# A selective-scan stage: sum over states by accumulated transposes, softplus parts summed on TensorE, one more state's input product on GpSimd, B's rows loaded ahead

**Profiler page.** One profiled execution on the slowest core, in us unless ns is written; L12 is line 12 of the kernel. 1 busy time (PEld: TensorE's weight loads), 2 busy tenths in 40 slices (PEclk: granted clock), 3 DMA queues, 4 the chain that ended last, 5 costly groups with the idle time before them and its releaser, 6 DMA issues. The chain is left out here.

```text
span 3177.5 us, 35887 instructions
## 1 busy us (share of the span) xinstructions
PE 2281.9 (72%) x8112; PEld 1232.9 (39%) x8112; DVE 2219.4 (70%) x3852; ACT 1600.4 (50%) x2391; POOL 2415.4 (76%) x1525
## 2 busy tenths in 40 slices
PE   2218999058888888788887888888878622279990
PEld 2116777013333333333333333333333211157770
DVE  6432221639999999999999999999999776412224
ACT  2213332266666667666666776666667243223330
POOL 3664666339999999999999999999989657746661
PEclk9999999569989999899999999999999855589995
DMA  9614443724554545555455455554544441034435
GB/s 299 210 32 120 104 115 88 207 84 149 175 158 157 166 153 171 156 149 176 154 164 164 152 173 155 157 169 150 167 158 154 138 123 60 22 84 112 111 94 165
DMA packets 402289, 452.53 MB, mean 142 GB/s; under 512 B 47588, under 2 KB 253088, under 8 KB 399968
## 3 DMA queue, kind: packets, MB, share of 16 engines
q1 hardware_dynamic: 361632, 420.75, 44.0%
q0 software_dynamic: 30720, 24.63, 2.9%
q10 hardware_dynamic: 9856, 6.29, 0.6%
HBM read 375.18 MB, written 88.83 MB: 146 GB/s over the span
## 5 line engine op out<-in xcount | busy, mean ns | idle before, releaser
L1491 POOL TENSOR_TENSOR Hst<-Hst,Cb 128x1024 f32<-128x1024 f32 x512 | 1197.8, 2360 | 115.3 <-DVE Hst L1409 114.6
L1591 PE MATMUL Y_a<-Hst,ident 128*128 128x512 f32 x2048 | 977.2, 620 | 61.2 <-POOL Hst L1491 60.9
L1409 DVE TENSOR_TENSOR_SCAN Hst<-dA,DBX 128x512 f32<-128x512 f32 x832 | 964.6, 1200 | 0.0
L1591 PEld LDWEIGHTS Y_a<-Hst,ident 128*128 128x128 f32 x2048 | 391.9, 199 | 605.8 <-issue 445.0
L1403 DVE TENSOR_TENSOR DBX<-DTX,Bb 128x512 f32<-128x512 f32 x832 | 529.4, 682 | 95.3 <-DMA Bb<-bc_rows 89.7
L790 POOL DMA_INDIRECT y_rows<-ye,rows_out x320 | 393.3, 1229 | 259.1 <-DVE ye L764 178.8
L1329 ACT ACTIVATE dA<-dt,lt 128x511 f32<-128x511 f32 x832 | 532.9, 709 | 35.7 <-DVE dt L1370 21.0
L735 ACT ACTIVATE hT<-H,b 128x615 f32<-128x615 f32 x256 | 198.0, 774 | 385.7 <-PE H L715 381.5
L572 POOL DMA_INDIRECT xe_slots<-xn,sidx x256 | 257.9, 1008 | 150.1 <-issue 82.1
L700 PE MATMUL Y<-w,hT 128*128 128x128 f32 (+1 forms) x2560 | 318.0, 276 | 2.1 <-DVE ye L764 2.1
L715 PE MATMUL H<-xeT,w 128*128 128x512 f32 (+1 forms) x1024 | 309.5, 436 | 8.4 <-ACT hT L735 6.4
(11 more groups left out here) (150 smaller groups left out, 2402.3 us busy)
## 6 DMA issues: line engine op xcount, KB each, us to landing
Cb<-bc_rows SPq DMA_DIRECT2D x512, 256.0 KB, 3.4
Bb<-bc_rows SPq DMA_DIRECT2D x416, 256.0 KB, 3.6
w<-in_w SPq DMA_DIRECT2D x128, 256.0 KB, 3.7
Bs<-bc_rows SPq DMA_DIRECT2D x96, 256.0 KB, 4.8
xe_slots<-empty SPq DMA_DIRECT2D x10, 1983.4 KB, 23.5
xe<-xe_slots SPq DMA_DIRECT2D x64, 258.0 KB
yk<-y_rows SPq DMA_DIRECT2D x32, 512.0 KB, 6.1
y_rows<-zeros SPq DMA_DIRECT2D x8, 1024.0 KB, 12.5
```

The source lines that it names most:

```text
L1409: v_.tensor_tensor_scan(H[:, n % RH, h, :], dA[:, m % RA, h, :], DBX[:, h, :], 0.0, ALU.mult, ALU.add).then_inc(scanned, 1)
L1491: g_.tensor_tensor(H[:, n % RH], H[:, n % RH], Cb[:, s, :].unsqueeze(1).to_broadcast([P, EH, L]), ALU.mult).then_inc(h_times_c, 1)
L1591: ins = mm(Y[:, h, :], ident[:], H[:, n % RH, h, :], start=False, stop=(n == NST - 1))
```

**Timings so far.**

| | us |
|---|---|
| time, median of 3 runs | 3174.15 (3170.36 to 3180.48) |
| time of the profiled execution | 3179.22 |
| its span in the trace | 3177.5 |
| GpSimd (POOL) busy | 2415.4 (76%) |
| TensorE matmul (PE) busy | 2281.9 (72%) |
| VectorE (DVE) busy | 2219.4 (70%) |
| ScalarE (ACT) busy | 1600.4 (50%) |
| TensorE weight load (PEld) busy | 1232.9 (39%) |

**Reference program.**

```
xz = h @ in_w.T;  xc, z = split(xz)              # 256 channels each
xc = silu(causal_conv4(xc) + cb)
dt, B, C = split(xc @ xp_w.T)                    # 8, 16 and 16 columns
dt = softplus(dt @ dtp_w.T + dtp_b)
dA = exp(dt[..., None] * A);  dBu = (dt * xc)[..., None] * B      # 16 states
state_t = dA_t * state_(t-1) + dBu_t             # the scan over time
y = sum over the states of (state * C) + xc * D
out = (y * silu(z)) @ out_w.T                    # then added to the residual
```

**Modification.** The sum over the states is made by eight 128x128 transposes per state that accumulate in Y, which now has time in the partitions; z is projected in that layout, the gated y is transposed back in HB and evicted by ScalarE ahead of the output projection. The two GpSimd operations of lost_part become six products with the identity on TensorE, the logarithm goes to SBUF, and u1 is made as 1 - w1p. BY_POOL has four states instead of three. The sync engine loads B's rows three states ahead, over the unit's end, and the next unit's rows for GpSimd as well. The places of many pieces change.

```diff
-    STATS_AT, AGGR_AT, GATE_AT, SUM_AT = -9, -8, 3, 12
-    SCALARS_AT, LOST_AT, DTX_AT = -9, 9, 12
-    NORM_AT, HT_AT, SILU_X_AT, SILU_Z_AT, RESIDUAL_AT, DBL_AT, PARTS_AT, EXP_AT, LN_AT, DTX_COPY_AT = -2, 1, 8, 10, 13, 10, 13, 13, 13, 18
-    XT_AT, CONV0_AT, CONV1_AT, Z0_AT, Z1_AT, PROJECT_AT, XPROJ_AT, DTPROJ_AT = -5, -4, -4, -3, -1, 1, 0, 2
-    BY_POOL = (4, 8, 13)
-    PRODUCT_AT = {15: 4, 21: 8, 18: 13}
-    POWERS_AT = {26: 4, 29: 8, 31: 13}
-    RB, RC, RA, RH = 4, 4, 8, 8
+    STATS_AT, AGGR_AT, GATE_AT, SUM_AT = -10, -7, 2, 13
+    SCALARS_AT, DTX_AT = -6, 13
+    NORM_AT, HT_AT, SILU_X_AT, SILU_Z_AT, RESIDUAL_AT, DBL_AT, PARTS_AT, EXP_AT, LN_AT, DTX_COPY_AT = -3, 0, 4, 9, 10, 11, 12, 12, 14, 17
+    XT_AT, CONV0_AT, CONV1_AT, Z0_AT, Z1_AT, PROJECT_AT, XPROJ_AT, DTPROJ_AT, PARTS_SUM_AT = -6, -4, -4, -1, 0, 3, 4, 5, 9
+    YT_AT, YT_COPY_AT = 3, 9
+    BY_POOL = (3, 7, 10, 14)
+    PRODUCT_AT = {14: 3, 16: 7, 21: 10, 19: 14}
+    POWERS_AT = {21: 3, 26: 7, 28: 10, 31: 14}
+    RB, RC, RA, RH, B_AHEAD = 4, 4, 8, 8, 3
...
+    WHOLE = NN - NN % RB
+    B_SLOT = [m % RB if m < WHOLE else RB + m - WHOLE for m in range(NN)]
+    B_TURN = [B_SLOT[:m].count(B_SLOT[m]) for m in range(NN)]
+    B_TURNS = [B_SLOT.count(B_SLOT[m]) for m in range(NN)]
+    B_HELD = [max(k for k in range(NN + m) if B_SLOT[k % NN] == B_SLOT[m]) for m in range(NN)]
+    NB = RB + NN % RB
...
+                def load_for_pool(v, q):
+                    own_wait(sp, spare_s, bc_stored, 16 * v + 16)
+                    if NP:
+                        own_wait(sp, spare_s, ds_made, NP * v)
+                    for i, n in enumerate(BY_POOL):
+                        sp.dma_start(Bs[:, i, :], bc_dram[q, n].partition_broadcast(P)).then_inc(Bs_loaded[i], 16)
+                def load_b(v, q, m):
+                    s = B_SLOT[m]
+                    sp.wait_ge(dbu, EH * (NN * v + B_HELD[m] + 1))
+                    sp.dma_start(Bb[:, s, :], bc_dram[q, NORM[m]].partition_broadcast(P)).then_inc(B_loaded[s], 16)
                 def body(u, par, layer):
-                    own_wait(sp, spare_s, bc_stored, 16 * u + 16)
-                    for i, n in enumerate(BY_POOL):
-                        own_wait(sp, spare_s, ds_made, NP * u)
-                        sp.dma_start(Bs[:, i, :], bc_dram[par, n].partition_broadcast(P)).then_inc(Bs_loaded[i], 16)
                     for n in range(NST):
-                        if n in NORM:
-                            m = NORM.index(n)
-                            s = m % RB
-                            sp.wait_ge(dbu, EH * (NN * u + held_by(m, RB) + 1))
-                            sp.dma_start(Bb[:, s, :], bc_dram[par, n].partition_broadcast(P)
-                                         ).then_inc(B_loaded[s], 16)
+                        if n + B_AHEAD < NST:
+                            if n + B_AHEAD in NORM:
+                                load_b(u, par, NORM.index(n + B_AHEAD))
+                        elif exists(u + 1):
+                            if n + B_AHEAD == NST:
+                                load_for_pool(u + 1, 1 - par)
+                            if n + B_AHEAD - NST in NORM:
+                                load_b(u + 1, 1 - par, NORM.index(n + B_AHEAD - NST))
...
+                def evict_ybT(v):
+                    for h in range(EH):
+                        act.wait_ge(ybT_made, EH * v + h + 1)
+                        nc.scalar.copy(ybT[:, h, :], HB[:, h, :]).then_inc(ybT_ready, 1)
...
+                    nc.scalar.activation(u1[:], w1p[:], ACT.Identity, bias=1.0, scale=-1.0).then_inc(u1_ready, 1)
                 def softplus_log(v):
-                    act.wait_ge(w_ready, v + 1)
-                    nc.scalar.activation(HB[:], w1p[:], ACT.Ln).then_inc(ln_done, 1)
+                    act.wait_ge(u1_ready, v + 1)
+                    nc.scalar.activation(w1p[:], w1p[:], ACT.Ln).then_inc(ln_done, 1)
...
+                    own_wait(dve, spare_d, parts_summed, v + 1)
                     if over(v, 2):
                         own_wait(dve, spare_d, dA_ready, NN * (v - 1))
                         if NP:
                             own_wait(dve, spare_d, powers_ready, EH * NP * (v - 1))
                     dve.wait_ge(ln_done, v + 1)
-                    v_.scalar_tensor_tensor(dt[:, q], HB[:], neg_ln_one[:, 0:1], rel[:], ALU.add, ALU.add
+                    v_.scalar_tensor_tensor(dt[:, q], HB[:], neg_ln_one[:, 0:1], w1p[:], ALU.add, ALU.add
...
-                def lost_part(v):
-                    own_wait(pool, spare_p, u1_ready, v + 1)
-                    g_.tensor_tensor(u1[:], ux[:], u1[:], ALU.subtract).then_inc(lost_ready, 1)
-                    pool.wait_ge(lost_ready, v + 1)
-                    g_.tensor_tensor(rel[:], rel[:], u1[:], ALU.add).then_inc(rel_ready, 1)
...
+                    for t in range(2):
+                        o = DC - 1 + (2 * h + t) * P
+                        ins = mm(HB[:, 1 - h, t * DI:(t + 1) * DI], hT[:, o:o + P], W[:, w, OZ:OZ + DI],
+                                 start=True, stop=True)
+                    ins.then_inc(z_made, 1)
...
+                def sum_parts(v):
+                    pe.wait_ge(parts_ready, EH * v + EH)
+                    pe.wait_ge(u1_ready, v + 1)
+                    for h in range(EH):
+                        mm(HB[:, h, :], ident[:], rel[:, h, :], start=True, stop=False)
+                        mm(HB[:, h, :], ident[:], ux[:, h, :], start=False, stop=False)
+                        ins = mm(HB[:, h, :], ident[:], u1[:, h, :], start=False, stop=True)
+                    ins.then_inc(parts_summed, 1)
+                def transpose_y(v):
+                    pe.wait_ge(yb_ready, v + 1)
+                    for h in range(EH):
+                        for t in range(CT):
+                            ins = nc.tensor.transpose(HB[:, h, t * P:(t + 1) * P], yb[:, t, h * P:(h + 1) * P], ident[:])
+                        ins.then_inc(ybT_made, 1)
                 def project_out(v, w):
+                    pe.wait_ge(ybT_ready, EH * v + EH)
...
-                    for h in range(EH):
-                        o = ODG + h * P
-                        mm(Y[:, h, :], late[:, layer, o:o + P], xc[:, par, h, :], start=True, stop=False)
+                    for t in range(CT):
+                        for h in range(EH):
+                            o = ODG + h * P
+                            mm(Y[:, t, h * P:(h + 1) * P], xc[:, par, h, t * P:(t + 1) * P], late[:, layer, o:o + P],
+                               start=(t % 2 == 0 and h == 0), stop=False)
                     for n in range(NST):
                         pe.wait_ge(h_times_c, RC + NST * u + n + 1)
-                        for h in range(EH):
-                            ins = mm(Y[:, h, :], ident[:], H[:, n % RH, h, :], start=False, stop=(n == NST - 1))
+                        for t in range(CT):
+                            for h in range(EH):
+                                ins = mm(Y[:, t, h * P:(h + 1) * P], H[:, n % RH, h, t * P:(t + 1) * P], ident[:],
+                                         is_transpose=True, start=False,
+                                         stop=(n == NST - 1 and t % 2 == 1 and h == EH - 1))
```

More of the change, by code:

```diff
@@ L1051, in emit_attention @@
         xc = sb("xc", [P, 2, EH, L])
-        zs = sb("zs", [P, 2, EH, L])
+        zs = sb("zs", [P, 2, CT, DI])
         dt = sb("dt", [P, 2, EH, L])
@@ L1058, in emit_attention @@
         w1p = sb("w1p", [P, EH, L])
-        minus_one = sb("minus_one", [P, 1])
         one = sb("one", [P, 1])
@@ L1063, in emit_attention @@
         dblT = sb("dblT", [NX, L])
-        yb = sb("yb", [P, EH, L])
+        yb = sb("yb", [P, CT, DI])
+        ybT = sb("ybT", [P, EH, L])
         dA = sb("dA", [P, RA, EH, L])
         H = sb("Hst", [P, RH, EH, L])
-        Bb = sb("Bb", [P, RB, L])
+        Bb = sb("Bb", [P, NB, L])
         Cb = sb("Cb", [P, RC, L])
@@ L1071, in emit_attention @@
             DS = sb("DS", [P, NP, EH, L])
-        Y = top.enter_context(nc.psum_tensor("Y_a", [P, EH, L], F32))
+        Y = top.enter_context(nc.psum_tensor("Y_a", [P, CT, DI], F32))
         HB = top.enter_context(nc.psum_tensor("HB_a", [P, EH, L], F32))
@@ L1079, in emit_attention @@
         r_stored = sem("r_stored")
-        B_loaded = [sem(f"B_loaded{i}") for i in range(RB)]
+        B_loaded = [sem(f"B_loaded{i}") for i in range(NB)]
         C_loaded = [sem(f"C_loaded{i}") for i in range(RC)]
@@ L1102, in emit_attention @@
         ln_one_ready = sem("ln_one_ready")
-        lost_ready = sem("lost_ready")
-        rel_ready = sem("rel_ready")
+        parts_summed = sem("parts_summed")
         dt_ready = sem("dt_ready")
@@ L1115, in emit_attention @@
         yb_ready = sem("yb_ready")
+        ybT_made = sem("ybT_made")
+        ybT_ready = sem("ybT_ready")
         out_ready = sem("out_ready")
@@ L1203, in _ @@
                 load_head_residual(1)
+                load_for_pool(0, 0)
```

(55 more changed lines are left out.)

**Predicted.** The prediction took DVE to set the pace in the attention stage: 3174 less 90 (wait for B's row) and 38 (multiply) gives 3046, plus about 3 for the tail and 13 for new waits gives 3062 us, between 3040 and 3130.

**Effect.** Change in run time: -2.5%.

The kernel with the change takes 3094.37 us (median, 3093.82 to 3095.57), the kernel before 3174.86 us: a ratio of 0.9746, with a 95% interval of 0.9729 to 0.9763. The forecast was 3062 us, with 3040 to 3130 as its range.

A forecast was written before the change was run, and what follows sets the result against it.

The forecast's parts named there:

- this term, 90 us: At the first multiply of each unit, DVE's 2.8 us wait for B's row vanishes with loading ahead: 89.7 us over the kernel.
- 38 for the multiply: In each unit a fourth state's dt*x*B moves to GpSimd, taking a 1.20 us multiply off DVE: 38 us, on the path.
- the 13 us for new waits: In the shared HB banks the longer relay (transpose, evict, project, softplus, sum) now and then comes late for dt: 13 us.
- the way to the other side: TensorE falls to its lower clock, its steps double, HB's relay comes about 6 us late per unit: near 3240 us; slower 0.10.
- The tail of the last unit: At the kernel's end the last unit's tail gets longer, adding about 3 us.
- The transposes of a state: TensorE's sum over the states falls from 1.91 us a state to eight transposes of about 1.2 us, off the path.

**Why the prediction was right in its direction and 32 us too low.**

**The main cause of the 80 us is that DVE no longer waits for B's row at the start of each unit.** That wait was 89.7 us before and is gone after. With the new loading of B's rows alone (a fifth slot, and the loads three states ahead), put into the kernel before, the time was 3079.06 us against 3174.65 us: all of the gain, and 15 us below the 3094.37 us of the whole change. The forecast had this term, 90 us, and it was right. The rest of the change, which the forecast put at 22 us of gain (38 for the multiply less 16 for the tail and new waits), cost about 15 us instead. In the profiled executions 7.5 us of them lie between the first gate and the last (1676.2 us with the loading alone, 1683.7 with the whole change); a gate is DVE's multiply of y by silu(z), one in each unit. Another 5.9 us are the longer tail.

The forecast named the loading ahead, and in passing slots that were read several states earlier. In the kernel before, the slot alone was not enough. Thirteen rows went round four slots, so a unit's first row had to go where the last row of the unit before was still being read; its load was issued only when that last multiply was over (at 1604.78 us) and the first multiply could start at 1610.19. A fifth slot without loading ahead gave 17 us: the row was then issued right behind five other loads, and was used 6.98 us after its issue. The fifth slot with loading ahead gave 96 us. That loading ahead on four slots would have gained nothing is read from the code (the load waits for the slot's last reader) and was not run. In the changed kernel loading ahead is worth less: with each row loaded at its own state it took 3109.15 us, 15 us more, and DVE waited 4.0 us for B's rows. There the fourth state on GpSimd leaves twelve rows for four slots, so that the first row's slot is free earlier, which is read from the slots. That GpSimd, without the two operations of lost_part, also frees C's slots sooner was only argued.

**The step that failed is the 13 us for new waits**, put in for a relay over TensorE and ScalarE that now and then comes late for dt, the input of each unit's scans. They were 38.7 us: in nearly every unit DVE waits, 1.2 us in the mean, for TensorE's softplus sum before it can make dt. These 26 us more and 3 us more for the tail make 29 of the 32 us by which the forecast was too low. The wait is as much as the fourth state's multiply was to bring (forecast 38 us, said to lie on the path), and the two are the same time: the relay set that stretch, so a multiply taken off DVE only made DVE wait. With three states on GpSimd in place of four the changed kernel took 3091.72 us, much the same, and DVE was busy 480 us of the 480 between 1400 and 1880.

**The wait itself is TensorE's clock.** The forecast had this as the way to the other side, with 6 us a unit; it came true with 1.2 us, inside the gain. From 1539 to 1545 us TensorE was busy only 3.06 of 6 us. The granted clock fell from 1.00 to 0.50, 1.2 of 2.4 GHz, behind an idle time of 2.31 us in that stretch, and the sum's first products ran slower: the median pass over relu's part took 960 ns, and 592 ns where the clock was up. Two useless products ahead of the sum, in the gap, brought the clock back before the sum began. The sum then took 5.2 us in place of 6.9, the wait for dt went to 11.5 us in all (1.3 of them for the sum), most units to 53.28 us, and the kernel to 3061.18 us, close to the 3062 that were forecast. With the clock up the fourth state does pay: a unit takes 53.28 us, and 54.47 with three states and no such products. The Trainium skill says in "TensorE: Matmul & The Clock Gate", section "What's actually happening", that the throttled state is the default and activity releases it. These rows agree: with the two products 0.57 was granted from 1536 to 1539 us, in which most of them ran, and 1.00 in the 6 us behind.

So idle time on TensorE made the kernel slower here. That the gaps come from the cheaper transposes (1.07 us a state for 1.91) and from pieces in the shared PSUM banks that wait for ScalarE is read from the timeline; no run put the longer products back. The Trainium skill says in "TensorE: Matmul & The Clock Gate", section "Part 4: PE-mode transpose", that the full clock doesn't engage in transpose mode, since a transpose doesn't count as busy in the same way. The measurement differs: with sixteen transposes in the gap in place of the two products the kernel took 3061.69 us, and after 4 us of nothing but transposes the sum ran at the full clock. From the first gate to the last it took 1655.3 us with either filler, and 1683.7 without. So it isn't the kind of work that keeps the clock down.

**The smaller terms.** The tail of the last unit was put at 3 us more and is 5.9: from the last gate to the start of the last eviction 9.26 us (2436.59 to 2445.85) against 3.37 before (2528.37 to 2531.74), since y is transposed and evicted first. The transposes of a state were put at 1.2 us and took 1.07. From the first gate to the last the kernel before took 1766.9 us and the changed one 1683.7; that difference of 83.1 us less the longer tail is 77 us, and 80.5 were measured. The rest isn't resolved.

**What to carry to other kernels.**

Before a load is moved ahead, look which slot it goes into. Here the numbering of four slots started anew with each round of thirteen rows, so the first row of a round fell on the slot of the last row of the round before, and its load had to wait for that reader. When work is taken off the engine that sets the pace, check whether another relay ends in the same stretch; here 38 us of multiplies became 38.7 us of waiting. Idle time on TensorE ahead of a step that others wait for can cost time through the clock: useless work in the gap was worth 33 us by the medians, 28 of them between the first gate and the last.

**What the runs showed of the hardware.**

Between 1539 and 1545 us of the changed kernel TensorE was busy 3.06 of 6 us, with an idle time of 2.31 us in it; the granted clock was 1.00 from 1539 to 1542 us, 0.88 from there to 1545 and 0.50 from there to 1551. With two products or sixteen transposes added behind that gap it was back at 1.00 when the sum began, so plain 128x128 transposes brought it back as well as products did. In one unit, a transfer that was issued 2.9 us earlier, relative to the multiply before it, but right behind five other loads, took 6.98 us from its issue to the multiply that reads it in place of 5.41.
